# A transformer's matmul operands as pairs of 16-bit floats, with the weights of both layers kept on chip

**Profile.** How to read it: one execution, slowest core, us unless ns; L and a number is a source line. 1 busy time by engine, 2 the same in 40 slices (tenths; PEclk the granted TensorE clock), 3 DMA queues, 4 the chain that set the end, 5 groups by cost and what they waited for, 6 DMA issues and landing times.

```text
span 2547.4 us, 56243 instructions
## 1 busy us (share of the span) xinstructions
PE 2247.6 (88%) x22202; PEld 1748.9 (69%) x22202; DVE 1796.2 (71%) x5453; ACT 1037.9 (41%) x3115; POOL 643.3 (25%) x506
## 2 busy tenths in 40 slices
PE   6888888856999995896799999999889999999997
PEld 5777777745888884564576666776667667766675
DVE  5555555566777764896667778777885787777784
ACT  2333333312323321443434555445442554455552
POOL 0000000005333213541433123331351234322330
PEclk9999999999999997997889999999998999999999
DMA  3000000004333213331000000000000000000000
GB/s 140 11 11 12 11 11 11 11 8 113 85 86 116 81 34 93 114 91 67 1 1 1 1 1 1 1 1 24 11 23 16 17 14 17 12 11 18 13 17 17
DMA packets 63443, 84.35 MB, mean 33 GB/s; under 512 B 13972, under 2 KB 51432, under 8 KB 63192
## 3 DMA queue, kind: packets, MB, share of 16 engines
q1 hardware_dynamic: 56664, 63.65, 8.1%
q0 software_dynamic: 6528, 17.25, 2.5%
HBM read 59.38 MB, written 21.50 MB: 32 GB/s over the span
## 4 chain that ended last, share of the span: by engine, by line
PE 31%; DVE 16%; ACT 4%; issue 2%; POOL 0%; DMA 0%; ACTq 0%; DVEq 0%; POOLq 0%
PE bank L1423 6%; PE bank L1439 5%; PE bank L1497 4%; PE bank L1396 3%; PE bank L1473 3%; PE bank L1486 2%; DVE qk_rows L1685 2%; DVE ss L1690 2%; PE bank L1466 2%; PE bank L1464 2%; PE bank L1452 1%; DVE xn_raw L1757 1%; DVE pr L1718 1%; DVE rs L1689 1%; DVE rs L1688 1%
## 5 line engine op out<-in xcount | busy, mean ns | idle before, releaser
L1341 POOL TENSOR_TENSOR qk_rows<-qk_rows,rs 128x512 f32<-128x512 f32 x128 | 165.1, 1290 | 810.8 <-DVE rs L1689 810.8
L675 ACT ACTIVATE gelu<-p_h,b 128x360 f32<-128x360 f32 x192 | 107.8, 561 | 274.2 <-PE p_h L616 272.0
L1718 DVE CUSTOM_DVE_ANT_0 pr<-bank,mask 128x128 f32<-128x128 f32 (+1 forms) x512 | 158.3, 349 | 64.5 <-PE bank L1466 62.5
L1396 PE MATMUL bank<-wqkv_hi,hs_hi 128*128 128x512 f32 x384 | 165.7, 432 | 13.0 <-DVE wqkv_lo L1262 13.0
L1423 PE MATMUL bank<-xn_hi,w1f_hi 128*128 128x512 f32 (+1 forms) x352 | 147.4, 419 | 27.2 <-ACT on L1591 21.7
L746 POOL DMA_INDIRECT rin<-h_rows,tok x72 | 113.5, 1576 | 223.9 <-PE p_t L602 175.9
L1614 ACT ACTIVATE sq<-bank 128x512 f32<-128x512 f32 x128 | 76.5, 598 | 223.2 <-PE bank L1396 180.2
L230 ACT ACTIVATE t_f<-p_f 128x32 f32<-128x32 f32 x256 | 50.6, 198 | 268.4 <-PE p_f L158 268.4
L630 PE MATMUL p_y<-w_hi,hid_hi 128*120 128x256 f16 x576 | 157.0, 273 | 0.0
L630 PE MATMUL p_y<-w_hi,hid_lo 128*120 128x256 f16 x576 | 157.0, 273 | 0.0
L630 PE MATMUL p_y<-w_lo,hid_hi 128*120 128x256 f16 x576 | 157.0, 273 | 0.0
(11 more groups left out here) (297 smaller groups left out, 7244.2 us busy)
## 6 DMA issues: line engine op xcount, KB each, us to landing
w_raw<-in_L_ffn_W SPq DMA_DIRECT2D x16, 1024.0 KB, 9.7
expert_rows<-yout SPq DMA_DIRECT2D x24, 360.0 KB, 3.1
xt<-in_xT_tb SPq DMA_DIRECT2D x4, 1024.0 KB, 9.8
h_rows<-rows SPq DMA_DIRECT2D x32, 128.0 KB, 1.7
xr<-in_x_rows SPq DMA_DIRECT2D x8, 512.0 KB, 5.8
x_kept<-x SPq DMA_DIRECT2D x16, 256.0 KB, 2.9
x_chunk<-x_kept SPq DMA_DIRECT2D x16, 256.0 KB, 2.8
out_features<-x SPq DMA_DIRECT2D x16, 256.0 KB, 2.2
```

The lines of the kernel that those rows point to most:

```text
L675: nc.scalar.activation(gelu[u % 3][:, :], p_h[u % 3][:, :], ACT.Gelu, bias=b1[c // CPE][:, j:j + 1], scale=1.0 / E_SCALE).then_inc(gelu_re ...
L1341: nc.gpsimd.tensor_tensor(t, t, rs[m % 2][:, :], ALU.add).then_inc(added, 1)
L1396: last = mm(bank[QB(m)][:, :], tok, wqkv[b][:, k, w * INNER:(w + 1) * INNER], start=(k == 0 and a + b == 0), stop=(k == KD - 1 and a == 1))
L1718: last = V.tensor_tensor_reduce(out=pr[g][b % 3][:, i:j], in0=bank[S_BANKS[g]][:, i:j], in1=mask[:, i:j], scale=-1.0, scalar=3e38, op0=ALU ...
```

**Timings so far.**

- time, median of 3 runs: 2551.14 us (2549.8 to 2555.96)
- time of the profiled execution: 2549.51 us
- its span: 2547.4 us
- PE busy: 2247.6 us (88%)
- PE weight load busy: 1748.9 us (69%)
- DVE busy: 1796.2 us (71%)
- ACT busy: 1037.9 us (41%)
- POOL busy: 643.3 us (25%)

**Task.**

```python
def _layer(x, wqkv, qs, ksc, wo, lg, lb, w1, b1, w2, b2):
    b, n, _ = x.shape
    h = shift_token(x)
    qkv = h @ wqkv
    q, k, v = jnp.split(qkv, 3, axis=-1)
    ...
    q = l2norm(q) * qs
    k = l2norm(k) * ksc
    q, k = rotary_xpos(q, k)
    o = local_attention(q, k, v)
    o = o.transpose(0, 2, 1, 3).reshape(b, n, INNER)
    x = x + o @ wo
    h = shift_token(x)
    mu = h.mean(-1, keepdims=True)
    var = h.var(-1, keepdims=True)
    h = (h - mu) / jnp.sqrt(var + 1e-05) * lg + lb
    h = h @ w1 + b1
    a, g = jnp.split(h, 2, axis=-1)
    h = a * jax.nn.gelu(g, approximate=False)
    x = x + h @ w2 + b2
    return x
```

**Change tried.** All split operands of the transformer (weights, rows, attention results, normed rows, gated rows) become pairs of 16-bit floats. The weights are multiplied by 16 before they are split, and the scale is taken out again where the results leave PSUM. Each layer has weight tiles of its own. Layer 0 is loaded into places under tiles that are not used yet and split at the start; layer 1 is loaded through one staging tile of 1536 columns, a part at a time, and GpSimd splits one part in each of turns 1 to 6 with three operations. The folded bias of layer 1 is computed at the end of turn 7 instead of turn 8, with three 16-bit products a block where there were two 32-bit ones, and b2 becomes one more row of w2, against a constant row of the gated values.

```diff
+W_SCALE = 16.0
+W_BACK = 1.0 / W_SCALE
...
-    mem["hs"] = split("hs", [P, KD, PAIR, LX])
+    mem["hs"] = [sb(f"hs_{h}", [P, KD, PAIR, LX], F16) for h in ("hi", "lo")]
...
+    half = lambda n, s: [sb(f"{n}_{h}", s, F16) for h in ("hi", "lo")]
+    wqkv = [half(f"wqkv{l}", [P, KD, 3 * INNER]) for l in layers]; wo = [half(f"wo_a{l}", [P, HC, D]) for l in layers]
+    w1 = [half(f"w1f{l}", [P, KD, W1_COLS]) for l in layers]; w2 = [half(f"w2f{l}", [P, FK, D]) for l in layers]
+    stage = sb("stage", [P, 3 * INNER])
...
+    def split_here(e, v, parts, ready, n):
+
+        for hi, lo, raw in parts:
+            v.tensor_scalar(hi, raw, W_SCALE, None, ALU.mult).then_inc(ready, 1)
+        e.wait_ge(ready, n + len(parts))
+        for hi, lo, raw in parts:
+            v.scalar_tensor_tensor(lo, raw, W_SCALE, hi, ALU.mult, ALU.subtract).then_inc(ready, 1)
+
+    def split_on_pool(pool, hi, lo, raw, ready, n):
+
+        pool.tensor_scalar(raw, raw, W_SCALE, None, ALU.mult).then_inc(ready, 1)
+        pool.wait_ge(ready, n + 1)
+        pool.tensor_copy(hi, raw).then_inc(ready, 1)
+        pool.wait_ge(ready, n + 2)
+        pool.tensor_tensor(lo, raw, hi, ALU.subtract).then_inc(ready, 1)
...
-        sp.wait_ge(qkv_done, 12 * NP_)
-        load_wqkv(1)
-        sp.wait_ge(wo_done, 2 * NP_)
-        load_wo(1)
...
+        sp.wait_ge(wo_w1_ready, WO_STEPS + W1_STEPS)
+        load_qkv(1, 0, stage[:, :], stage_in)
+        sp.wait_ge(next_ready, 3)
+        load_qkv(1, 1, stage[:, :], stage_in)
...
-            if n == NP_ - 1:
-                split_weights(pool, nc.gpsimd, wqkv, wqkv_in, 32, wqkv_ready, 1)
-            if p == 0:
-                split_weights(pool, nc.gpsimd, wo, wo_in, 16 * (l + 1), wo_ready, l)
...
+            if 1 <= n <= 6:
+                next_weights(n)
...
-                        for a in range(2):
-                            last = mm(bank[7][0:size, j:j + 1], w1[a][:, k, o:o + size].bitcast(F32), lgb[:, att[0], 1, k:k + 1],
-                                      start=(k + a == 0), stop=(k + a == KD))
+                        for a, b in HALVES:
+                            last = mm(bank[7][0:size, j:j + 1], w1[l][a][:, k, o:o + size], beta[b][:, l, k:k + 1],
+                                      start=(k == 0 and a + b == 0), stop=(k == KD - 1 and a == 1))
...
-                if ffn is not None and m == 4 and ffn[1] == 0:
-                    split_weights(dve, V, w2, w2_in, 32 * (ffn[0] + 1), w2_ready, ffn[0])
             norms(n)
+            if n == 0:
+                dve.wait_ge(w2_in, 64)
+                split_here(dve, V, [(w2[0][0][r, c, :], w2[0][1][r, c, :], raw_w2[r, c, :]) for r, c in w2_rows], w2_ready, 0)
```

More of the change, by code:

```diff
@@ L45, in sb, with over @@
         t = ctx.enter_context(nc.sbuf_tensor(n, s, d))
-        place[n] = nc.sbuf_base - 4 * int(np.prod(s[1:]))
+        place[n] = nc.sbuf_base - (2 if d == F16 else 4) * int(np.prod(s[1:]))
         return t
-    def over(n, below, s, d=F32):
-        return nc.alloc_sbuf_tensor_at(n, s, d, offset=place[below])
+    def over(n, below, s, d=F32, skip=0):
+        return nc.alloc_sbuf_tensor_at(n, s, d, offset=place[below] + skip)
     def split(n, s):
@@ L1166, in transformer @@
     sb, over, split = placing(nc, ctx)
-    wqkv = split("wqkv", [P, KD, 3 * INNER]); wo = split("wo_a", [P, HC, D])
-    w1 = split("w1f", [P, KD, W1_COLS]); w2 = split("w2f", [P, FK, D])
-    b1, b2, lgb, tabs, qks, mask = mem["attention_constants"]
+    layers = range(DEPTH)
+    half = lambda n, s: [sb(f"{n}_{h}", s, F16) for h in ("hi", "lo")]
+    wqkv = [half(f"wqkv{l}", [P, KD, 3 * INNER]) for l in layers]; wo = [half(f"wo_a{l}", [P, HC, D]) for l in layers]
+    w1 = [half(f"w1f{l}", [P, KD, W1_COLS]) for l in layers]; w2 = [half(f"w2f{l}", [P, FK, D]) for l in layers]
+    stage = sb("stage", [P, 3 * INNER])
+    b1, lgb, tabs, qks, mask = mem["attention_constants"]
+    beta = half("beta", [P, DEPTH, KD])
     hs = mem["hs"]
     x1_chunk = mem["x1_chunk"]
-    b1e = sb("b1e", [P, 2 * FK - 1])
+    b1e = sb("b1e", [P, DEPTH, 2 * FK - 1])
     tab = sb("tab", [P, 2, 2, WINS, DH])
@@ L1176, in transformer @@
     qk = [[qk_rows[w][:, t, :] for w in range(2)] for t in range(NQ)]
-    oT = [over(f"oT_{h}", f"qk_rows{w}", [P, HC, C2], F32R) for w, h in enumerate(("hi", "lo"))]
+    oT = [over(f"oT_{h}", f"qk_rows{w}", [P, HC, C2], F16) for w, h in enumerate(("hi", "lo"))]
     rs = [sb(f"rs{q}", [P, INNER]) for q in range(2)]
@@ L1189, in transformer @@
     lnv, rstd, xc = on[:, 0, :], on[:, 1, :], on[:, 2:4, :]
-    xn = split("xn", [P, KD, C2])
-    sqx = xn[2]
-    pT_pairs = [over(f"pT_{g}", f"xn_{h}", [P, 2, 3, WIN]) for g, h in enumerate(("hi", "lo"))]
+    xn_raw = sb("xn_raw", [P, KD, C2])
+    xn = half("xn", [P, KD, C2]) + [xn_raw]
+    sqx = xn_raw
+    pT_pairs = [over(f"pT_{g}", below, [P, 2, 3, WIN]) for g, below in enumerate(("xn_raw", "xn_hi"))]
     pT = [[pT_pairs[g][:, q, :, :] for q in range(2)] for g in range(2)]
[L1196 to L1201, removed]
+    hh_hi_all, hh_lo_all = half("hh", [P, FK, C2])
+    hh_raws = [sb(f"hh_raw{q}", [P, C2]) for q in range(2)]
+    hh = [[hh_hi_all[:, (c + 1) % FK, :] for c in range(FK)], [hh_lo_all[:, c, :] for c in range(FK)],
+          [hh_raws[c % 2][:, :] for c in range(FK)]]
+    raw_qkv = [over(f"raw_qkv{k}", f"qkT{k}", [P, 3 * INNER]) for k in range(KD)]
+    raw_wo = over("raw_wo", "hh_hi", [P, HC, D], skip=2 * C2)
+    raw_w1 = [over("raw_w1_0", "hh_hi", [P, W1_COLS], skip=2 * C2 + 4 * HC * D), over("raw_w1_1", "stage", [P, W1_COLS])]
+    raw_w2 = over("raw_w2", "on", [P, FK, D])
+    KSZ = FSZ[:-1] + [FSZ[-1] + 1]
     bank = [ctx.enter_context(nc.psum_tensor(f"bank{q}", [P, 512], F32)) for q in range(8)]
@@ L1209, in transformer @@
     cst_in, cst_ready = mem["cst_in"], sem("tr_cst_ready")
-    wqkv_in, wo_in, w1_in, w2_in = sem("wqkv_in"), sem("wo_in"), sem("tr_w1_in"), sem("tr_w2_in")
-    wqkv_ready, wo_ready, w1_ready, w2_ready = sem("wqkv_ready"), sem("wo_ready"), sem("w1_ready"), sem("w2_ready")
+    wqkv_in, wo_w1_in, w2_in, stage_in = sem("wqkv_in"), sem("wo_w1_in"), sem("tr_w2_in"), sem("stage_in")
+    wqkv_ready, wo_w1_ready, w2_ready, next_ready = sem("wqkv_ready"), sem("wo_w1_ready"), sem("w2_ready"), sem("next_ready")
+    WO_STEPS, W1_STEPS, NEXT_STEPS = 3, 6, 3 * 7
     hs_step, xn_step = mem["hs_step"], sem("xn_step")
@@ L1250, in transformer @@
     HALVES = ((0, 0), (0, 1), (1, 0))
[L1252 to L1262, removed]
+    def split_here(e, v, parts, ready, n):
[10 more added lines that the diff above has]
+        pool.tensor_tensor(lo, raw, hi, ALU.subtract).then_inc(ready, 1)
+    flat = lambda a: a.rearrange("p k n -> p (k n)")
+    w2_rows = ((slice(0, P), slice(0, FK - 1)), (slice(0, KSZ[-1]), slice(FK - 1, FK)))
     blk = ctx.enter_context(nc.Block())
@@ L1267, in _ @@
     def _(sp):
[L1268 to L1277, removed]
@@ L1294, in _, with load_qkv, load_wo, load_w1 @@
[L1294 to L1298, removed]
+        def load_qkv(l, k, to, done):
+            sp.dma_start(to, A["L1_ffn_wqkv"][l].rearrange("(k p) n -> p k n", p=P)[:, k, :]).then_inc(done, 16)
+        def load_wo(l, to, done):
+            sp.dma_start(to, A["L1_ffn_wo"][l].rearrange("(k p) n -> p k n", p=P)).then_inc(done, 16)
+        def load_w1(l, k, to, done):
+            src = A["L1_ffn_w1"][l].rearrange("(k p) n -> p k n", p=P)[:, k, :]
+            for o, frm, size in W1_PARTS:
+                sp.dma_start(to[:, o:o + size], src[:, frm:frm + size]).then_inc(done, 16)
@@ new lines, in load_w2 @@
+        def load_w2(l, to, done):
+            full, c = (FK - 1) * P, FSZ[-1]
+            sp.dma_start(to[:, 0:FK - 1, :], A["L1_ffn_w2"][l][0:full].rearrange("(k p) n -> p k n", p=P)).then_inc(done, 16)
+            sp.dma_start(to[0:c, FK - 1, :], A["L1_ffn_w2"][l][full:FF]).then_inc(done, 16)
+            for k in range(KD):
+                sp.dma_start(to[c:c + 1, FK - 1, k * P:(k + 1) * P], A["b2f"][:, l, k:k + 1].rearrange("p o -> o p"),
+                             allow_slow_non_contiguous=True).then_inc(done, 16)
@@ new lines, in _ @@
+        for k in range(KD):
+            load_qkv(0, k, raw_qkv[k][:, :], wqkv_in)
+        load_wo(0, raw_wo[:, :, :], wo_w1_in)
+        for k in range(KD):
+            load_w1(0, k, raw_w1[k], wo_w1_in)
+        load_w2(0, raw_w2, w2_in)
+        sp.wait_ge(wo_w1_ready, WO_STEPS + W1_STEPS)
+        load_qkv(1, 0, stage[:, :], stage_in)
+        sp.wait_ge(next_ready, 3)
+        load_qkv(1, 1, stage[:, :], stage_in)
+        sp.wait_ge(next_ready, 6)
+        load_wo(1, stage[:, 0:HC * D].rearrange("p (k n) -> p k n", k=HC), stage_in)
@@ L1300, in load_x1 @@
+        sp.wait_ge(next_ready, 9)
+        load_w1(1, 0, stage, stage_in)
+        sp.wait_ge(next_ready, 12)
+        load_w1(1, 1, stage, stage_in)
+        sp.wait_ge(next_ready, 15)
+        load_w2(1, stage[:, :].rearrange("p (k n) -> p k n", k=FK), stage_in)
```

(88 more changed lines are left out.)

44 lines of the change are left out of this document (18 added, 26 removed).

**After the run.** Change in run time: -2.4%.

The changed kernel takes 2490.46 us, the median of four runs (2487.28 to 2496.69), beside 2551.93 us for the kernel before; the ratio is 0.9759, with a 95% interval of 0.9744 to 0.9774. The profiled execution took 2496.69 us, its span is 2494.8 us.

A forecast was written before the change was run, and what follows sets the result against it. PE was taken to mostly set the pace, DVE part of each turn. 2551 - 27 (matmuls) - 26 (change of layer) - 6 (turn 0's bias columns) + 21 (splits) gave about 2513, with small gains 2510 us; range 2486 to 2532.

The forecast's parts named there:

- That PE mostly sets the pace of a turn: Transformer turns of about 78.3 us: PE busy some 148 of 155 us, DVE 124, so PE mostly leads.
- The worth of the 16-bit matmuls: Transformer's split matmuls: 3.0 us a turn, about 1.7 us of it where PE leads, some 27 us over sixteen turns.
- That DVE had no gap from the fourth head's rotation to the last gate: Within each transformer turn: DVE runs without a gap in that stretch, so a faster PE earns little there.
- the price of a product: 512-column split matmuls: start distance falls from 0.231 to 0.216 us, 0.015 us on each of 198 a turn.
- The change of layer: Turns 7 to 9: 31 us too much and a few more, from weight splits and bias columns; about 26 us back.
- the bias columns that stay: Change of layer: only PE's bias columns remain, as single-pass 16-bit products, some 6 us.
- The price of the splits: GpSimd passes hold up DVE's probability scaling: 3 us in each of turns 1 to 6, 18 us; turn 0, 3 us.
- The strongest way to the other side: Whole transformer: DVE sets every turn, matmuls earn nothing, GpSimd splits paid whole, other work slower: 2562 us; slower had chance 0.04.

**Why the forecast of faster was right, and where its sum was wrong.**

The kernel got 61 us faster (2551.93 to 2490.46 us, ratio 0.9759); forecast were 41 us, with a range that holds the result. (A turn is the work on one pair of sequences; a steady one has no weights to bring in, and the excess of a turn is what it takes over a steady one.) The main cause is the format: with 16-bit pairs and 16-bit bias columns alone, weights kept and split as before, the kernel took 2477.9 us, 77 us less than the kernel before measured beside it (2555.05 us) and 12.6 us less than the changed kernel. By its trace 47 us of this are the shorter turns (78.26 to 75.35 us) and some 24 us the two blocks of bias columns (14.4 and 13.9 us, now 2.0 and 1.9). Keeping both layers on chip and splitting layer 1 early, with the scaling, costs that 12.6 us net (19 us between the two profiled executions). That the forecast came within 20 us is in part luck: the gains were put at 59 us and came to some 91 (47 from the matmuls, 32 at the change of layer, 12 in turn 0's bias columns), the costs were put at 21 us and came to some 41 (35.5 for layer 1, some 6 in turn 0), and the two errors offset each other.

**That PE mostly sets the pace of a turn: right.** A steady turn fell from 78.26 to 75.33 us, and it did so too with the format alone (75.35 us), though DVE's work in it hardly changed (62.3 us busy before, 61.3 after).

**The worth of the 16-bit matmuls, put at 27 us: too small, 47 measured** (16 x 2.93 us). The forecast took 3.0 us a turn from the distance of two starts inside a run of products, and let 1.3 us of it go because DVE leads in part of the turn. The second half of this was right in size: the steps of PE that hold a wait grew by 1.25 us a turn, 1.1 us of it at the wait for the first gelu (1.01 to 2.15 us), and from GpSimd's first to its eighth addition a turn lost only 0.2 us (19.07 to 18.84). That DVE had no gap from the fourth head's rotation to the last gate was not quite so: it sat idle for 2.67 us ahead of the first gate, waiting for ACT. The step that failed is the first half, the price of a product. All steps from one start to the next in one steady turn, by PE's timeline:

| steps of PE in turn 12, us | before | after | difference |
|---|---|---|---|
| from one weight product to the next, inside a run | 37.24 | 34.76 | -2.48 |
| into a run behind attention products, or behind a weight product with another number of rows: up to the second product | 5.60 | 4.34 | -1.26 |
| into a run behind transposes or the norm's 32-bit sums: up to the second product | 3.04 | 2.91 | -0.13 |
| steps that hold a wait of over 0.2 us | 5.19 | 6.44 | +1.25 |
| all others | 27.20 | 26.88 | -0.32 |
| sum | 78.27 | 75.33 | -2.94 |

Without the waits a turn earns 4.2 us, where 3.0 were put. The distance inside a run was right (0.2326 us became 0.2157 us), though its 0.015 us was 0.017, and twice the 0.109 us that it started from is 0.218 and not its 0.216. What was missing are mainly the eleven places where weight products follow attention products or a weight product with another number of rows (128 or 42): there the second 32-bit product came 0.33 to 0.34 us after the first, the second 16-bit one 0.23 us, some 0.11 us less each time. Why the 32-bit ones are slower there is not shown.

The Trainium skill, TensorE: Matmul & The Clock Gate, "Back-to-back issue gap", gives N / 2.4 + 2.5 ns for an isolated matmul of N columns at the full clock, 215.8 ns for 512 columns by my estimate from it, and about 131 ns for 512 columns in a sustained stream. This trace's runs of 16-bit products stay at 215.7 ns, which agrees with the first and not with the second; the measurement decides. The 32-bit pairs lie 17 ns over it. Their weight loads took 188 ns in PE's rows of a steady turn and the 16-bit ones 98 ns; whether the loads make the difference is not shown, as no run isolates it.

**The change of layer, put at 26 us back: 32.3 measured.** Its excess fell from 37.8 to 5.4 us. The step that was mis-sized is the bias columns that stay: put at 6 us, they take 2.0. Before they took 14.4 us: each of the 44 products ran as two matmuls with a 32-bit weight load, 0.22 us a product at a granted clock of 1.00, and from 1934 us on 0.43 us a product at 0.50 to 0.51, the 1.2 GHz level, although PE was busy all the time. That is 12.4 us at the change of layer, and 11.9 us in turn 0 (13.9 to 2.0). It does not need the staging: with the format alone the excess of turns 7 to 9 was 22.6 us, 15.2 us less than before. Moving layer 1's loads and splits away took another 17.2 us off these turns, and put 29.4 us on turns 1 to 6 and 6.1 us on turn 0.

**The price of the splits, put at 18 us for turns 1 to 6 and 3 us for turn 0: about half of what it was.** The forecast had GpSimd's passes hold up DVE, at 3 us a turn. Without layer 1's loads and splits those six turns have 1.8 us of excess instead of 36.9, and the kernel takes 2455.0 us, 35.5 us less. So the mechanism was right and the size was off, for two reasons. The three passes over 1536 columns were put at 6.5 us and took 8.75 us (turns 3 to 5 had 1024 and 1386 columns), as the scaling pass is the slowest of the three (4.15 us for 1536 columns, beside 1.46 for the copy and 3.14 for the subtraction); without it in layer 1's splits the kernel took 2469.3 us, 21 us less. And the operations they hold up are not only the scaling of probabilities, but also the subtraction and the cast of the last two gates, which come first: three of them took 8.5 us beside GpSimd's passes in turn 1 and 1.8 us there with layer 1's splits left out.

**A second loss behind the first was not seen.** PE runs dry behind DVE and then runs at 1.2 GHz, half its clock, for a time. The table of busy times by stretch shows it for turn 2 of the changed kernel:

```profile
1397.00:1402.00 5.00, 2.44 (x19) 1.50 (x18) 4.93 (x4) 4.03 (x6) 4.85 (x3) 1.00 0.00 0
1402.00:1407.00 5.00, 2.05 (x14) 0.75 (x11) 4.97 (x5) 0.00 (x0) 3.93 (x2) 1.00 0.00 0
1407.00:1412.00 5.00, 4.28 (x18) 2.15 (x19) 2.85 (x19) 3.73 (x16) 0.00 (x0) 0.52 0.35 105
1412.00:1417.00 5.00, 5.00 (x22) 3.17 (x22) 2.65 (x14) 2.05 (x9) 0.00 (x0) 0.50 0.00 0
```

PE is busy for 2.44 and 2.05 of 5 us while DVE is held up by GpSimd; then the granted clock is 0.52 and 0.50 for ten microseconds, and that turn takes 84.81 us. Turn 1, with the same passes, has a clock of 0.98 on average and takes 82.36 us, so the larger part of turn 2's excess is the hold-up itself. In turn 3 the passes had 1024 columns, 6.4 us in all; the clock stayed at 1.00, and the turn took 76.05 us.

The hold-up itself is the one that the Trainium skill tells in SBUF — State Buffer, "Who interferes with whom": GpSimd and DVE share a pair of ports, and a DVE copy, cast or scalar operation in a two-port mode, or a DVE operation with two SBUF inputs against a GpSimd operation that reads SBUF, contends for it; whichever issues first keeps the pair for its whole instruction. The trace agrees in turn 1: the gates' first operation, which has one input in PSUM, kept its 0.74 us with GpSimd's subtraction of the next rows running (1313.66 us), while a subtraction with both inputs in SBUF took 3.58 us under the scaling pass, and 0.69 us in the same place without a split, and a cast 1.45 us instead of 0.42.

**The strongest way to the other side did not come.** It had two parts: the matmuls earning nothing because DVE sets every turn, and every split paid whole. The first was false, as a steady turn fell by 2.93 us. The second was nearly true for the long splits (7.0 and 9.5 us of excess for 8.75 us of passes in turns 1 and 2), but not for the short one of turn 3 (0.7 us for 6.4 us). Layer 1's splits and loads cost 35.5 us, where the format brought 77.

**The remainder.** Turn 0 is 6 us longer than with the format alone (77.04 and 70.95 us): its w1 and wo go through the scaling pass as well (2.8, 3.7 and 3.9 us of GpSimd) and DVE splits w2 there. With layer 1's loads and splits left out it still took 76.25 us. No run separates these parts. In the profiled executions the transformer's first addition also comes 4.4 us later in the changed kernel than before (1203.0 and 1198.5 us), 2.3 us later with the format alone; the cause of this stays open.

**What to carry to other kernels.**

Price a change of matmul format by whole runs of products, from the last product of other work to the second one of the run, and not only by the distance inside a run: where short runs stand between attention products, a third of the gain lay in the starts (1.3 of 4.2 us a turn). Look at both steps there, as behind transposes what the second product gained the first one lost. Moving weight preparation from a stall between layers into "idle" time of GpSimd is not free where DVE works from SBUF at that time; look at what DVE does in the very microseconds where the operations would land, and count the passes. When one change has several parts, try the smallest alone: here the format without the second set of weights, the staging and the scaling was faster than the whole change, 2477.9 us beside 2490.5.

**What the runs showed of the hardware that was not expected.**

- GpSimd's multiplication by a constant, in place on 32-bit data, took 4.15 us for 1536 columns (2.7 ns each), longer than a subtraction of two tiles (3.14 us) and almost three times a copy with a change of format (1.46 us).
- 32-bit products of 512 columns that are one matmul each start 0.2326 us apart, 16-bit ones 0.2157 us. Behind attention products the first 32-bit step is 0.33 to 0.34 us long, the first 16-bit one 0.23 us. Behind transposes these are 0.32 us and 0.22 us, but there the step from the last transpose to the first product is 0.03 us with 32-bit and 0.11 us with 16-bit products.
- 66 one-column products with 16-bit weights took 2.0 us, some 30 ns each, at a granted clock of 1.00. 44 with 32-bit data, two matmuls each, took 14.4 us: 220 ns each at a clock of 1.00 and 430 ns at 0.50 to 0.51. The clock fell while PE was busy with them without a gap.
- Single turns of 77.0 to 77.3 us, with a clock of 0.98, turn up in all four kernels with 16-bit pairs, in different turns, beside steady ones of 75.33 to 75.35 us; their cause stays open.
